# A graph layer on eight batches: the hi halves of eleven shells move from ScalarE to GpSimd, in newly ordered instruction streams

**Profiler page.** How to read it: one execution, slowest core, us unless ns; L and a number is a source line. 1 busy time by engine, 2 the same in 40 slices (tenths; PEclk the granted TensorE clock), 3 DMA queues, 4 the chain that set the end, 5 groups by cost and what they waited for, 6 DMA issues and landing times.

```text
span 412.1 us, 7146 instructions
## 1 busy us (share of the span) xinstructions
PE 399.2 (97%) x2672; PEld 217.5 (53%) x2672; DVE 168.6 (41%) x586; ACT 138.0 (33%) x324; POOL 108.3 (26%) x122
## 2 busy tenths in 40 slices
PE   5989999999999999999999999999999999999996
PEld 5867776545444444444444444444444444444475
DVE  2899999842046201650048004620165005800002
ACT  1799999855013111041104110311104110411121
POOL 1133424533104510451034200441045103420120
PEclk9999999999999999999999999999999999999999
DMA  7999971027500140011300140014001130010001
GB/s 242 332 327 331 330 224 41 28 66 192 153 2 25 52 123 4 26 41 40 101 2 25 51 127 0 25 51 125 3 25 49 43 87 2 25 52 25 25 27 51
DMA packets 59177, 36.07 MB, mean 88 GB/s; under 512 B 2192, under 2 KB 55696, under 8 KB 59152
## 3 DMA queue, kind: packets, MB, share of 16 engines
q1 hardware_dynamic: 55888, 34.15, 28.6%
q10 hardware_dynamic: 3264, 1.57, 1.4%
HBM read 27.33 MB, written 8.39 MB: 87 GB/s over the span
## 4 chain that ended last, share of the span: by engine, by line
PE 64%; DVE 18%; POOL 6%; SPq 4%; issue 3%; DMA 1%; ACT 1%; POOLq 0%; DVEq 0%; ACTq 0%
PE acc L1136 18%; PE acc L1138 18%; PE acc L1137 18%; DVE stage L814 7%; DVE stats L802 5%; POOL rstd L441 4%; PE acc L1236 3%; SPq L264 2%; PE tp L1119 2%; DVE mv L807 2%; PE tp L1143 2%; DVE stage L794 2%; SPq L267 2%; PE tp L1108 2%; DMA mat<-in_adj_dram 1%
## 5 line engine op out<-in xcount | busy, mean ns | idle before, releaser
L1136 PE MATMUL acc<-mat,g 128*128 128x512 f16 x496 | 188.0, 379 | 0.4 <-DVE g L566 0.4
L1138 PE MATMUL acc<-mat,g 128*128 128x512 f16 x496 | 188.0, 379 | 0.0
L1137 PE MATMUL acc<-mat,g 128*128 128x512 f16 x496 | 188.0, 379 | 0.0
L794 DVE SCALAR_TENSOR_TENSOR stage<-stage,acc 128x512 f16<-128x512 f16 x31 | 21.1, 685 | 190.2 <-ACT stage L1040 190.2
L1138 PEld LDWEIGHTS acc<-mat,g 128*128 128x128 f16 x496 | 48.5, 98 | 58.5
L1136 PEld LDWEIGHTS acc<-mat,g 128*128 128x128 f16 x496 | 48.5, 98 | 51.6 <-DVE g L566 0.6
L1137 PEld LDWEIGHTS acc<-mat,g 128*128 128x128 f16 x496 | 48.5, 98 | 50.9
L433 POOL TENSOR_TENSOR stage<-stage 128x512 f32<-128x512 f32 x31 | 45.0, 1453 | 84.9 <-ACT stage L1049 84.9
L1049 ACT ACTIVATE stage<-tp,y_out 128x128 f32<-128x128 f32 x124 | 35.3, 368 | 88.4 <-PE tp L1145 85.1
L1040 ACT ACTIVATE stage<-acc 128x512 f16<-128x512 f32 x31 | 18.6, 601 | 86.2 <-PE acc L1138 85.1
L814 DVE TENSOR_SCALAR stage<-stage,mv,gain 128x128 f32<-128x128 f32 x96 | 30.7, 393 | 22.6 <-POOL gain L443 22.6
(11 more groups left out here) (69 smaller groups left out, 348.0 us busy)
## 6 DMA issues: line engine op xcount, KB each, us to landing
stage<-in_x_dram SPq DMA_DIRECT2D x16, 512.0 KB, 5.0
out_dram<-stage SPq DMA_DIRECT2D x31, 256.0 KB, 2.3
stage<-in_adj_dram SPq DMA_DIRECT2D x24, 256.0 KB, 5.4
mat<-in_adj_dram SPq DMA_DIRECT2D x14, 256.0 KB, 6.6
mat<-in_adj_dram SPq DMA_DIRECT2D x10, 192.0 KB, 6.0
xln<-in_x_dram ACTq DMA_DIRECT2D x12, 128.0 KB, 4.5
stage<-in_adj_dram SPq DMA_DIRECT2D x2, 448.0 KB, 6.9
stage<-in_adj_dram SPq DMA_DIRECT2D x4, 192.0 KB, 5.4
```

What stands on the lines that cost most here:

```text
L794: nc.vector.scalar_tensor_tensor(out=u16[:, j % 2, 1], in0=u16[:, j % 2, 0], scalar=U_DOWN, in1=acc[:, j, :], op0=ALU.mult, op1=ALU.subtra ...
L1136: nc.tensor.matmul(acc[:, j, :], g[:, par, m, 0, :], mat[:, m, 0, cols], start=(m == 0), stop=False)
L1137: nc.tensor.matmul(acc[:, j, :], g[:, par, m, 1, :], mat[:, m, 0, cols], start=False, stop=False)
L1138: return nc.tensor.matmul(acc[:, j, :], g[:, par, m, 2, :], mat[:, m, 1, cols], start=False, stop=(m == NB - 1))
```

**Timings so far.**

| | us |
|---|---|
| median of three runs | 414.95 |
| the profiled execution's own time | 413.93 |
| its span in the trace | 412.1 |

**Task.**

```python
def _L0_gnn_ref(H, W, A):
    HW = jnp.einsum('bnf,fo->bno', H, W)
    A_norm = jax.nn.relu((A + A.T) * 0.5)
    D = jnp.sum(A_norm, axis=1)
    D_safe = jnp.where(D > 0, D, 1.0)
    d_inv_sqrt = jnp.where(D > 0, D_safe ** (-0.5), 0.0)
    DAD = d_inv_sqrt[:, None] * A_norm * d_inv_sqrt[None, :]
    L_norm = jnp.eye(N, dtype=H.dtype) - DAD
    out = jnp.einsum('nm,bmo->bno', L_norm, HW)
    return jax.nn.relu(out)
h = jnp.maximum(_layernorm(x, axis=-1), 0.0)
x = x + _L0_gnn_ref(h, L0_gnn_W, adj)
```

**Change tried.**

`ACT_HI` falls from 16 to 4: the hi halves of shells 4 to 14 are now made by Pool (its `hi_half`, a `tensor_scalar` from float32 to float16), and `lo_half` of those shells waits for Pool's semaphore. Shells 0 to 3 stay with ACT. The eleven calls leave ACT's list and enter Pool's, and the lists of PE, Pool, DVE and ACT are all ordered anew. What is computed stays the same. Cut to its core (DVE's and ACT's lists only in part):

```diff
@@ -40,7 +40,7 @@
     BPC = CW // P
     NCH = N // CW
     RING, XLN, DIAG, BANKS = 87, 4, 3, 4
-    EARLY, ACT_HI = NB // 2, 16
+    EARLY, ACT_HI = NB // 2, 4
     HALF = NB // 2
     HCW = CW // 2
     LAST = B * NCH - 1
@@ -215,16 +215,16 @@
             return 2 if k + 1 < NB else 1
 
         PE_ORDER = (
-            "T0.0 W12 T0.1 W12 T0.2 W12 T0.3 W10 T1.0 W14 T1.1 W28 T1.2 M0.0 T1.3 M0.1 M0.2 T2.0 C0 "
-            "M0.3 P0.0 T2.1 T2.2 T2.3 P0.1 P0.2 T3.0 P0.3 T3.1 C1 M1.0 M1.1 T3.2 M1.2 P1.0 M1.3 T3.3 "
-            "P1.1 C2 T4.0 M2.0 P1.2 T4.1 M2.1 M2.2 T4.2 P1.3 T5.0 P2.0 M2.3 P2.1 T5.1 P2.2 T5.2 C3 P2.3 "
-            "M3.0 M3.1 M3.2 T6.0 T6.1 P3.0 C4 M4.0 P3.1 P3.2 M4.1 M4.2 T6.2 T7.0 P3.3 C5 T7.1 M5.0 T7.2 "
-            "P4.0 P4.1 T8.0 M5.1 T8.1 M5.2 P4.2 P4.3 T9.0 C6 P5.0 T9.1 M6.0 P5.1 M6.1 P5.2 M6.2 M7.0 "
-            "P5.3 C7 C8 T10.0 M7.1 P6.0 T10.1 P6.1 P6.2 M8.0 T11.0 P6.3 T11.1 P7.0 P7.1 P7.2 T12.0 M8.1 "
-            "C9 M9.0 P7.3 M9.1 P8.0 T13.0 P8.1 P8.2 C10 T14.0 P8.3 M10.0 P9.0 M10.1 P9.1 C11 P9.2 P9.3 "
-            "C12 M11.0 M12.0 P10.0 T15.0 P10.1 P10.2 M13.0 C13 P10.3 P11.0 C14 P11.1 P11.2 M14.0 P11.3 "
-            "P12.0 P12.1 P12.2 P12.3 P13.0 P13.1 P13.2 P13.3 P14.0 P14.1 P14.2 P14.3 P15.0 P15.1 P15.2 "
-            "P15.3 "
+            "T0.0 W12 T0.1 W12 T0.2 W12 T0.3 W10 T1.0 W14 T1.1 W28 T1.2 M0.0 T1.3 C0 M0.1 T2.0 T2.1 "
+            "M0.2 P0.0 T2.2 P0.1 T2.3 P0.2 M0.3 T3.0 P0.3 T3.1 C1 M1.0 M1.1 P1.0 M1.2 T3.2 T3.3 M1.3 "
+            "P1.1 C2 T4.0 M2.0 T4.1 P1.2 M2.1 T4.2 M2.2 P1.3 P2.0 T5.0 P2.1 M2.3 T5.1 C3 T5.2 P2.2 P2.3 "
+            "M3.0 M3.1 T6.0 M3.2 C4 M4.0 T6.1 T6.2 M4.1 P3.0 P3.1 M4.2 P3.2 C5 M5.0 M5.1 T7.0 P3.3 M5.2 "
+            "P4.0 T7.1 P4.1 M6.0 T7.2 P4.2 T8.0 M6.1 P4.3 C6 T8.1 T9.0 P5.0 P5.1 T9.1 M6.2 P5.2 P5.3 "
+            "T10.0 P6.0 C7 T10.1 P6.1 M7.0 T11.0 M7.1 P6.2 C8 M8.0 T11.1 P6.3 M8.1 P7.0 P7.1 M9.0 C9 "
+            "P7.2 P7.3 P8.0 C10 M9.1 M10.0 P8.1 M10.1 T12.0 M11.0 T13.0 P8.2 P8.3 P9.0 P9.1 C11 T14.0 "
+            "P9.2 P9.3 P10.0 P10.1 C12 P10.2 C13 M12.0 P10.3 T15.0 M13.0 P11.0 P11.1 P11.2 P11.3 C14 "
+            "M14.0 P12.0 P12.1 P12.2 P12.3 P13.0 P13.1 P13.2 P13.3 P14.0 P14.1 P14.2 P14.3 P15.0 P15.1 "
+            "P15.2 P15.3 "
         ).split()
         steps = [(u[0], *(int(n) for n in u[1:].split("."))) for u in PE_ORDER]
 
@@ -378,43 +378,54 @@
             g_neg2(0)
             variances(1)
             roots(1)
+            g_neg2(1)
             variances(2)
-            g_neg2(1)
             roots(2)
-            g_neg2(2)
             variances(3)
             roots(3)
+            g_neg2(2)
+            variances(4)
+            hi_half(4)
+            roots(4)
             g_neg2(3)
-            variances(4)
-            roots(4)
             variances(5)
+            hi_half(5)
+            g_neg2(4)
             roots(5)
+            hi_half(6)
             variances(6)
-            g_neg2(4)
             roots(6)
             g_neg2(5)
+            g_neg2(6)
             variances(7)
-            g_neg2(6)
+            hi_half(7)
             roots(7)
+            hi_half(8)
             variances(8)
+            hi_half(9)
             roots(8)
+            variances(9)
             g_neg2(7)
-            variances(9)
             variances(10)
             roots(9)
+            hi_half(10)
             g_neg2(8)
-            g_neg2(9)
+            hi_half(11)
             roots(10)
             variances(11)
+            g_neg2(9)
             g_neg2(10)
+            variances(12)
             roots(11)
-            variances(12)
+            hi_half(12)
+            hi_half(13)
             roots(12)
             g_neg2(11)
             variances(13)
+            variances(14)
+            hi_half(14)
             roots(13)
             g_neg2(12)
-            variances(14)
             roots(14)
             g_neg2(13)
             variances(15)
...
@@ -569,221 +580,221 @@
             dve.wait_ge(ident_done, 1)
             nc.vector.tensor_copy(ident16[:, :], ident[:, :]).then_inc(ident16_done, 1)
 
+            statistics2(0)
             sums(0, 0)
-            statistics2(0)
+            sums(0, 1)
             aggregate2(0)
-            sums(0, 1)
             sums(0, 2)
             sums(0, 3)
+            degree(0)
             sums(1, 0)
-            degree(0)
             positive(0)
             lo_half(0, 1, HALF)
             gains2(0)
+            lo_half(0, HALF, NB)
             shifts2(0)
-            lo_half(0, HALF, NB)
             diagonal(0)
             sums(1, 1)
             sums(1, 2)
+            statistics2(1)
             sums(1, 3)
-            statistics2(1)
+            g_lo2(0)
+            add_colsums(0)
             aggregate2(1)
             sums(2, 0)
             diagonal_lo(0)
-            add_colsums(0)
-            g_lo2(0)
             degree(1)
             positive(1)
+            sums(2, 1)
             diagonal(1)
+            gains2(1)
+            shifts2(1)
             statistics2(2)
-            sums(2, 1)
-            gains2(1)
...
-            gains2(12)
-            statistics2(14)
-            diagonal_lo(11)
-            g_lo2(11)
+            diagonal_lo(12)
             shifts2(12)
+            diagonal(13)
             aggregate2(14)
+            statistics2(15)
+            lo_half(14, 15, NB)
             sums(15, 0)
-            add_colsums(13)
+            g_lo2(12)
             degree(14)
-            lo_half(14, 15, NB)
-            add_colsums(14)
+            aggregate2(15)
             gains2(13)
             shifts2(13)
-            diagonal(13)
-            g_lo2(12)
-            diagonal_lo(12)
             positive(14)
+            add_colsums(14)
+            degree(15)
+            diagonal(14)
+            positive(15)
             diagonal_lo(13)
-            diagonal(14)
-            degree(15)
+            gains2(14)
+            shifts2(14)
             diagonal_lo(14)
-            gains2(14)
-            positive(15)
-            shifts2(14)
-            statistics2(15)
             g_lo2(13)
-            aggregate2(15)
             gains2(15)
-            diagonal(15)
             g_lo2(14)
             shifts2(15)
+            diagonal(15)
+            g_lo2(15)
             diagonal_lo(15)
-            g_lo2(15)
             dve.wait_ge(w_hi_done, 1)
             nc.vector.scalar_tensor_tensor(out=w16[:, 1], in0=w_sb[:, :], scalar=W_UP, in1=w16[:, 0],
...
             mirror(2, 2)
             relu(4, 0, NCH, rowacc)
             norm_2(3)
             mirror(2, 3)
+            relu(5, 0, NCH, rowacc)
             diagonal_hi(3)
-            g_hi2(3)
-            hi_half(4, 5, NB)
             mirror(3, 0)
             mirror(3, 1)
+            g_hi2(3)
             mirror(3, 2)
-            relu(5, 0, NCH, rowacc)
-            hi_half(5, 6, NB)
             mirror(4, 0)
             norm_2(4)
+            mirror(4, 1)
             diagonal_hi(4)
-            diagonal_hi(5)
-            mirror(4, 1)
             g_hi2(4)
             mirror(4, 2)
             relu(6, 0, NCH, rowacc)
+            mirror(5, 0)
+            mirror(5, 1)
             norm_2(5)
-            mirror(5, 0)
+            mirror(5, 2)
+            diagonal_hi(5)
+            diagonal_hi(6)
+            mirror(6, 0)
+            norm_2(6)
             g_hi2(5)
-            hi_half(6, 7, NB)
-            mirror(5, 1)
+            mirror(6, 1)
+            g_hi2(6)
             relu(7, 0, NCH, rowacc)
-            mirror(5, 2)
-            hi_half(7, 8, NB)
-            norm_2(6)
             relu(8, 0, NCH, rowacc)
-            g_hi2(6)
-            hi_half(8, 9, NB)
-            mirror(6, 0)
-            mirror(6, 1)
+            relu(9, 0, NCH, rowacc)
             mirror(6, 2)
+            norm_2(7)
             mirror(7, 0)
-            diagonal_hi(6)
-            relu(9, 0, NCH, rowacc)
-            diagonal_hi(7)
-            norm_2(7)
-            mirror(7, 1)
             g_hi2(7)
             relu(10, 0, NCH, rowacc)
-            hi_half(9, 10, NB)
+            mirror(7, 1)
+            diagonal_hi(7)
+            mirror(8, 0)
             norm_2(8)
             g_hi2(8)
-            mirror(8, 0)
             diagonal_hi(8)
+            mirror(8, 1)
+            mirror(9, 0)
+            relu(11, 0, NCH, rowacc)
             norm_2(9)
-            hi_half(10, 11, NB)
-            mirror(8, 1)
             g_hi2(9)
+            mirror(9, 1)
+            mirror(10, 0)
             diagonal_hi(9)
-            relu(11, 0, NCH, rowacc)
-            hi_half(11, 12, NB)
-            mirror(9, 0)
-            mirror(9, 1)
-            relu(12, 0, NCH, rowacc)
-            hi_half(12, 13, NB)
...
```

More of the change, by code:

```diff
@@ L592, in _ @@
             diagonal_lo(0)
-            add_colsums(0)
-            g_lo2(0)
             degree(1)
             positive(1)
+            sums(2, 1)
             diagonal(1)
+            gains2(1)
+            shifts2(1)
             statistics2(2)
```

(196 more changed lines are left out.)

**Predicted.** The prediction took PE as saturated from 56 us, with DVE pacing the sums and lo halves before. 414.95 - 0.6 us of lo-half waits, nothing at the tail, gave 414.35, say 414.3 us, likely between 412.5 and 416.0 us.

**Effect.** The edit cost 1.3% of the run time.

The changed kernel took 419.62 us, median of four runs (418.66 to 421.56), against 414.77 us for the kernel before: a ratio of 1.0129, 95% interval 1.0100 to 1.0158. It is slower by about 4.9 us.

A forecast was written before the change was run, and what follows sets the result against it.

The forecast's parts named there:

- DVE loses nothing: Shells' stage: DVE, nearly full, was to lose no time and stay the pace of the sums and lo halves.
- PE is busy without a gap from 56 us, so only the time before 55 us counts: Shells' stage: PE saturated from 56 us, so a gain could come only from its idle time before about 55 us.
- The gain is half of the 1.2 us of waits on lo halves: Column sums on PE: of 1.2 us of waits on lo halves, 0.6 us was to be saved.
- 8.8 us off ACT, 8.6 us onto Pool: Hi halves of shells 4 to 14, 66 blocks: 8.8 us leave ACT, 8.6 us go to Pool, a quarter to half busy.
- The way to the other side: Pool's in-order list: hi halves before roots delay the last g's 2.5 us, 1.7 us lost, 416.6 us; slower by over 0.3%: 0.23.

**Why the prediction was wrong.**

**The main cause.** The forecast was no measurable change, 414.3 us, and the kernel got 4.9 us slower, 419.62 us, because DVE is held up in the shells' stage, in two ways. DVE has little room there: in the kernel before it is busy for 5.72 to 5.83 of every 6 us from 38 to 62 us, and when only its statistics were moved earlier in that kernel, so that it waited 4.2 us for x rows, the time rose by 6.8 us.

The first hold-up is a wait in DVE's own list. The statistics of shell 9's x rows now stand ahead of sums that PE and ACT need next, while the load of these rows, now behind the norm of shell 6 in ACT's list, is issued at 55.61 us instead of 50.89 us and lands 6.35 us later. DVE stands still for 4.31 us. With only these statistics put later, the changed kernel took 417.67 us, so this wait costs 1.95 us of the median's loss (1.1 us between the fastest executions).

The second is Pool's new work itself: while Pool makes a hi half, small DVE instructions last until it is done (gain 0.89 instead of 0.22 us). The hi halves moved to Pool in the old lists, with nothing else changed, cost 5.2 us. About 2 us go with these hold-ups, by the difference between kernels in which DVE's small instructions were written with one tensor input: this form made the kernel before 2.0 us slower and left the two kernels with hi halves on Pool within 0.2 us of what they were. This holds if the form costs the same in all of them, and it counts only the hold-ups that the form removes. That leaves 4.9 - 1.95 - 2.0 = about 1 us, no more than these figures are uncertain by, to the hold-ups that stay, the order of the lists and Pool's queue, which no run shows apart. Nor do the shares simply add up: either half of the change alone, Pool in the old lists (+5.2 us) or the new lists with ACT (+5.7 us), costs about as much as both together.

**"DVE loses nothing."** This is the step that failed first: a term put at nothing. The prediction counted the work that moves between ACT and Pool and took DVE's time as fixed because no instruction of DVE's changed. DVE's busy time rose from 168.6 to 172.0 us, and its instructions after 38 us took 5.6 us longer than their usual times, against 0.6 us before; 3.3 us of it are in five small instructions that end with one of Pool's hi halves. DVE's idle wait of 4.31 us comes on top. The Trainium skill states the rule behind it, in "SBUF — State Buffer", section "SBUF: two separate sides": VectorE and GpSimd share one pair of SBUF ports as an exclusive lock for a whole instruction, which a VectorE instruction with two inputs in SBUF needs when GpSimd's instruction reads SBUF. This case's traces agree: in the kernel with only the hi halves moved, a degree of 0.15 us took 1.12 us and ended at 54.24 us, with Pool's hi half at 53.09 + 1.15 = 54.24 us.

**"PE is busy without a gap from 56 us, so only the time before 55 us counts."** This is true of the trace of before, and was read as a property of the stage. In the changed kernel it does not hold: PE is idle for 2 us from 61.2 us, and in the profiled execution it then runs at the 1.2 GHz level from about 63.5 to 70.4 us (granted clock 0.50). A full engine shows that a faster supply brings nothing; it does not show that a slower one costs nothing.

**"The gain is half of the 1.2 us of waits on lo halves."** The size was small but the sign was wrong: these waits rose to 2.6 us. ACT, relieved of the hi halves, waited longer for DVE: its waits on DVE's sums went from 9.8 to 16.2 us, on DVE's shifts from 4.5 to 10.9 us (from 8 us to the end of the stage).

**"8.8 us off ACT, 8.6 us onto Pool."** The size was right: Pool's eleven hi halves took 9.4 us, 862 ns each in the mean, 1.37 us for the longest, and DVE waited only 0.3 us for one of them.

**The way to the other side** named a root held up behind a hi half, the last g's 2.5 us late, and 416.6 us. The last g came 7.2 us late in the profiled execution (97.21 instead of 90.01 us), but PE reached it only at 98.50 us and did not wait for it: PE had lost its time earlier. The named mechanism exists. When only the hi halves are moved, DVE waits 0.76 us for a root behind a hi half, and 5.8 us for roots in all, against 3.5 us. In the changed kernel it is 4.2 us, and the long wait was on a DMA, which the prediction never looked at. The new lists were read as one block, without asking for any entry that waits on a load whether its issue had moved too.

**What to carry to other kernels.**

When instruction lists are reordered, check each entry that waits on a DMA against the place where that DMA is issued: here a load that had moved behind another instruction's wait was issued 4.7 us later by one engine, and the engine that needed its rows stood still for 4.31 us. Work moved off one engine onto GpSimd is not free for VectorE even if VectorE never waits on its result: look in the trace for small VectorE instructions that end with GpSimd's. And a change that only swaps the form of an instruction needs its own control, as the kernel before took 2.0 us longer with the one-input forms alone.

**What the runs showed of the hardware.**

The hold-up works in both directions, and turns a small shift in time into a larger one. In the kernel before, Pool's first root starts 0.23 us ahead of DVE's lo half and takes 0.88 us; in the changed kernel both start at 13.98 us, and the root takes 1.83 us, as in all the other traces taken, with 1.72 to 1.83 us.

```profile
14.03 0.88 POOL L367 TENSOR_TENSOR inv<-pre,minus_half 128x3 f32<-128x3 f32 x1 [5.83 <-DVE pre L505]
```

```profile
13.98 1.83 POOL L367 TENSOR_TENSOR inv<-pre,minus_half 128x3 f32<-128x3 f32 x1 [4.50 <-DVE pre L516]
```

About 1 us at the head of a kernel can thus hang on a few tenths. It is carried on: in the kernel with only the statistics of shells 8 and 9 moved, all lists are those of the kernel before up to about 52 us, but its first root takes 1.83 us, and the root of shell 5 starts at 46.62 us instead of 45.73 us.

```profile
45.73 0.87 POOL L367 TENSOR_TENSOR inv<-pre,minus_half 128x3 f32<-128x3 f32 x1
```

```profile
14.33 1.83 POOL L367 TENSOR_TENSOR inv<-pre,minus_half 128x3 f32<-128x3 f32 x1 [6.14 <-DVE pre L505]
...
46.62 0.87 POOL L367 TENSOR_TENSOR inv<-pre,minus_half 128x3 f32<-128x3 f32 x1
```

So about 0.9 us of every comparison with this one trace of the kernel before, such as the 7.6 us at the end of the stage, may come from the head and not from the change. Whether the kernel before always has its first root this short is not known; its profiled execution, 413.93 us, is its fastest on record, and how much of this is in its median, or in the 2.0 us of the one-input forms, is open.

What holds up an instruction with one tensor input can be read a little further. In the two kernels with hi halves on Pool and these forms, four gains (two elements for each partition) began during a hi half, and all four ended with it, within 0.03 us:

```profile
70.44 0.70 DVE L524 TENSOR_SCALAR gain<-inv 128x2 f32<-128x2 f32 x1 [0.76 <-POOL inv L367]
```

```profile
70.39 0.72 POOL L354 TENSOR_SCALAR mat<-stage 128x640 f16<-128x640 f32 x1
```

None of the degrees, positives and shifts of this form (one element for each partition) that began during a hi half was held up; one took its usual 0.19 to 0.21 us, a shift's pair 0.32 to 0.33 us. The two groups differ in the number of elements; no run changes that alone.
